# Stores of the pair products issued by ScalarE, the last table copied in halves, and four transposed groups reordered

## The diff under test

ScalarE issues the stores of chunks 0, 1 and 2 between its own copies; SyncE issues the loads only. The copy of the last small table out of PSUM is made in two halves, of 256 columns each; `grams(0)` waits for the first half and for the second before its third fill, which reuses that bank. Group 4 of chunk 1 (`FIRST_GRAM - 1`) is copied by VectorE instead of ScalarE. The transposes of group 2 of the last chunk move ahead of `layer2(1)`, those of groups 3 and 4 ahead of `gram_strip(2)`, and the copies of these groups move ahead of other work on ScalarE and VectorE.

```diff
--- before.py
+++ after.py
@@ -304,7 +304,7 @@
 
         def on_vector(n):
 
-            return n >= FIRST_GRAM and turns[n][1] % 2 == 0
+            return n == FIRST_GRAM - 1 or (n >= FIRST_GRAM and turns[n][1] % 2 == 0)
 
         def wait_placed(engine, n):
 
@@ -345,25 +345,13 @@
             sp.dma_start(b2_rep[:, :], b2_row.broadcast_to([P, H2])).then_inc(finish_in, 16)
             sp.dma_start(w3_rep[:, :], w3_row.broadcast_to([P, H2])).then_inc(finish_in, 16)
 
-            def store_pairs(c):
-                if c == 2:
-                    for j in range(BLOCKS):
-                        sp.wait_ge(pairs_in[0][j], 16)
-                sp.wait_ge(kept_act, 2 * (c + 1))
-                sp.wait_ge(kept_dve, 2 * (c + 1))
-                for strip in range(STRIPS):
-                    store_strip(sp, c, strip).then_inc(pairs_out[c], 16)
-
             def load_pairs(c):
                 sp.wait_ge(pairs_out[c], 16 * STRIPS)
                 for j in range(BLOCKS):
                     load_block(sp, c, j).then_inc(pairs_in[c][j], 16)
 
-            store_pairs(0)
-            store_pairs(1)
             load_pairs(0)
             load_pairs(1)
-            store_pairs(2)
             load_pairs(2)
             sp.wait_ge(layer1_done, M1)
             for strip in range(STRIPS - 1):
@@ -443,7 +431,8 @@
             def place_table(i):
 
                 act.wait_ge(table_used, i + 1)
-                nc.scalar.copy(feats[:, :, NG + i], looked_up_place(i)).then_inc(table_placed, 1)
+                for now in [slice(0, B)] if i < NS - 1 else [slice(0, 2 * P), slice(2 * P, B)]:
+                    nc.scalar.copy(feats[:, now, NG + i], looked_up_place(i)[:, now]).then_inc(table_placed, 1)
 
             def place_group(n):
                 act.wait_ge(group_turned, n + 1)
@@ -456,6 +445,16 @@
 
                         act.wait_ge(pairs_out[0], 16 * STRIPS)
                     keep_columns(nc.scalar.copy, c, n).then_inc(kept_act, 1)
+
+            def store_pairs(c):
+
+                if c == 2:
+                    for j in range(BLOCKS):
+                        act.wait_ge(pairs_in[0][j], 16)
+                act.wait_ge(kept_act, 2 * (c + 1))
+                act.wait_ge(kept_dve, 2 * (c + 1))
+                for strip in range(STRIPS):
+                    store_strip(act, c, strip).then_inc(pairs_out[c], 16)
 
             def keep_last(strip):
                 act.wait_ge(strip_done, strip + 1)
@@ -481,24 +480,28 @@
                 if i + 2 < NS:
                     split(i + 2)
                 for n in range(turned_by[i - 1] if i else 0, turned_by[i]):
-                    place_group(n)
+                    if not on_vector(n):
+                        place_group(n)
                 if i + 2 < NS:
                     select_last(i + 2)
                 if i == 4:
                     place_dense()
             place_group(index_of[2, 1])
             keep(0)
+            store_pairs(0)
             keep(1)
             place_group(index_of[2, 3])
+            store_pairs(1)
             keep(2)
             act.wait_ge(b1_in, 16)
             activate1(0)
+            store_pairs(2)
             keep_last(0)
             activate1(1)
             place_group(index_of[LAST, 1])
             keep_last(1)
+            place_group(index_of[LAST, 3])
             keep_last(2)
-            place_group(index_of[LAST, 3])
             keep_last(3)
             activate1(2)
             act.wait_ge(layer1_done, M1)
@@ -609,6 +612,7 @@
                 if i == 3:
                     index_last()
 
+            place_group(FIRST_GRAM - 1)
             place_group(index_of[2, 0])
             keep(0)
             place_group(index_of[2, 2])
@@ -623,11 +627,11 @@
             finish(0)
             keep_last(0)
             rectify1(1)
+            place_group(index_of[LAST, 2])
             finish(1)
             keep_last(1)
-            place_group(index_of[LAST, 2])
+            place_group(index_of[LAST, 4])
             keep_last(2)
-            place_group(index_of[LAST, 4])
             keep_last(3)
             for c in range(CHUNKS - 2, CHUNKS):
                 rectify1(c)
@@ -685,6 +689,8 @@
                     pe.wait_ge(table_placed, NS)
                     pe.wait_ge(dense_placed, 1)
                 for n in range(FILLS):
+                    if c == 0 and n == (NS - 1) % BANKS:
+                        pe.wait_ge(table_placed, NS + 1)
                     if c >= 1:
 
                         pe.wait_ge(kept_dve if n % 2 else kept_act, 2 * (c - 1) + n // 2 + 1)
@@ -785,12 +791,12 @@
             gram_strip(0)
             layer1(1, range(BLOCKS + 1))
             turn(index_of[LAST, 1])
+            turn(index_of[LAST, 2])
             layer2(1)
             gram_strip(1)
-            turn(index_of[LAST, 2])
-            gram_strip(2)
             turn(index_of[LAST, 3])
             turn(index_of[LAST, 4])
+            gram_strip(2)
             gram_strip(3)
             layer1(2, range(BLOCKS + 1))
             layer1(LAST, [0])
```

## The computation

```python
e = jnp.stack([tbl_0[ids[:, 0]], ..., tbl_25[ids[:, 25]]], axis=1)       # (512, 26, 128)
combined = jnp.concatenate([dense[:, None, :], e], axis=1)               # (512, 27, 128)
interactions = jnp.einsum('bfd,bgd->bfg', combined, combined)
pairs = interactions[:, IU0, IU1]                                        # upper triangle, 351
h = jnp.concatenate([dense, pairs, dense], axis=1)                       # (512, 607)
h = jnp.maximum(h @ W_top1 + b_top1, 0.0)                                # 512 wide
h = jnp.maximum(h @ W_top2 + b_top2, 0.0)                                # 256 wide
y = h @ W_top3                                                           # (512, 1)
```

## Baseline

| what | value |
|---|---|
| median of 3 runs | 113.12 us |
| lowest, highest | 111.55, 113.24 us |
| profiled execution: its time | 113.36 us |
| its span | 111.6 us |
| mean granted TensorE clock | 0.985 |
| busy: PE, DVE, ACT, POOL | 97.4, 62.7, 53.9, 64.1 us |

### One profiled run, no edit

How to read it: one execution, slowest core, us unless ns; L and a number is a source line. 1 busy time by engine, 2 the same in 40 slices (tenths; PEclk the granted TensorE clock), 3 DMA queues, 4 the chain that set the end, 5 groups by cost and what they waited for, 6 DMA issues and landing times.

```text
span 111.6 us, 2810 instructions
## 1 busy us (share of the span) xinstructions
PE 97.4 (87%) x1069; PEld 80.1 (72%) x1069; DVE 62.7 (56%) x141; ACT 53.9 (48%) x83; POOL 64.1 (57%) x69
## 2 busy tenths in 40 slices
PE   5988799999999999999996997750999996699990
PEld 2355588888888688888876997640998985599970
DVE  4499799899898797978702435040036036322323
ACT  4084957797889978979626232030021031312020
POOL 3778787787787877878777777777760000002000
PEclk9999999999999999999999999999599999999999
DMA  1899798858667486644446579995485211121000
GB/s 44 250 337 358 231 262 278 189 226 282 169 259 245 140 306 163 217 141 140 107 119 209 149 184 174 184 171 143 101 148 95 86 32 39 46 58 28 0 0 1
DMA packets 20701, 17.60 MB, mean 158 GB/s; under 512 B 14296, under 2 KB 15658, under 8 KB 20688
## 3 DMA queue, kind: packets, MB, share of 16 engines
q1 hardware_dynamic: 18452, 13.08, 42.4%
q0 software_dynamic: 1952, 3.95, 12.5%
q10 hardware_dynamic: 284, 0.39, 1.1%
HBM read 15.71 MB, written 1.70 MB: 156 GB/s over the span
## 4 chain that ended last, share of the span: by engine, by line
POOL 41%; PE 25%; issue 13%; DMA 8%; SPq 8%; DVE 3%; ACT 0%; ACTq 0%; DVEq 0%; POOLq 0%
POOL rows L396 41%; PE mlp L741 11%; SPq L248 6%; PE gram L756 6%; DMA pair_rows<-pairs_scratch 4%; PE gram L710 4%; DMA rows<-in_every_table,ids 3%; PE gram L741 2%; DMA ids<-in_ids_gather 2%; DVE products_last L283 1%; SPq L346 1%; PE turned L741 1%; PE turned L678 1%; DVE feats L300 1%; DVE h L592 0%
## 5 line engine op out<-in xcount | busy, mean ns | idle before, releaser
L396 POOL DMA_INDIRECT rows<-in_every_table,ids x45 | 48.1, 1069 | 14.6 <-issue 13.4
L664 PE MATMUL gram<-select,table_hi 128*128 128x512 f32 x88 | 34.5, 401 | 0.0
L664 PE MATMUL gram<-select,table_lo 128*128 128x512 f32 x88 | 33.8, 394 | 0.6 <-DVE table_lo L526 0.6
L520 DVE TENSOR_SCALAR select<-ids_rep,row_id 128x512 fp32r<-128x512 int32 x77 | 32.6, 490 | 1.3 <-DMA ids_rep<-in_ids_select 1.3
L664 PEld LDWEIGHTS gram<-select,table_lo 128*128 128x128 f32 x88 | 16.6, 188 | 4.4 <-DVE table_lo L526 1.1
L664 PEld LDWEIGHTS gram<-select,table_hi 128*128 128x128 f32 x88 | 16.5, 188 | 3.5
L446 ACT COPY feats<-gram 128x512 f32<-128x512 f32 x11 | 13.5, 1227 | 9.0 <-PE gram L664 9.0
L402 POOL DMA_INDIRECT rows<-in_every_table,ids_every x15 | 14.4, 963 | 4.6 <-issue 4.6
L526 DVE TENSOR_TENSOR table_lo<-table,mlp 128x1024 fp32r<-128x1024 f32 (+1 forms) x12 | 13.6, 1132 | 5.2 <-PE mlp L645 4.9
L421 ACT CAST table_hi<-table 128x1024 fp32r<-128x1024 f32 (+1 forms) x12 | 12.3, 1022 | 5.3 <-DMA table<-in_table_rows 5.3
L741 PE MATMUL mlp<-pair_rows,w1p 126*128 126x128 f32 (+1 forms) x72 | 10.1, 306 | 3.7 <-DMA pair_rows<-pairs_scratch 3.7
(11 more groups left out here) (55 smaller groups left out, 85.9 us busy)
## 6 DMA issues: line engine op xcount, KB each, us to landing
table<-in_table_rows SPq DMA_DIRECT2D x10, 512.0 KB, 5.9
ids_rep<-in_ids_select SPq DMA_DIRECT2D x11, 256.0 KB, 4.6
pairs_scratch<-products SPq DMA_DIRECT2D x12, 108.0 KB, 4.1
w1p<-in_w_pairs SPq DMA_DIRECT2D x3, 252.0 KB
rows<-in_every_table,ids POOLq DMA_INDIRECT x45, 4.4
table<-in_table_rows SPq DMA_DIRECT2D x2, 256.0 KB, 4.0
w1d<-in_w_dense SPq DMA_DIRECT2D x2, 256.0 KB, 2.7
w<-in_w SPq DMA_DIRECT2D x2, 256.0 KB, 3.1
```

The costliest lines, as they stand in the source:

```text
L396: pool.indirect_dma_start(rows[:, c % 2, n, :], None, every_table, bass.IndirectOffsetOnAxis(ids[:, col:col + 1], 0), element_offset=first ...
L520: nc.vector.tensor_scalar(select[i % 2][:, k, :], ids_rep[:, i % RAW, :], row_id[:, k:k + 1], None, ALU.is_equal).then_inc(select_done, 1)
L664: op = nc.tensor.matmul(looked_up_place(i), part[i % 2][:, k, :], select[i % 2][:, k, :], start=(part is table_hi and k == ks[0] == 0), st ...
```

## Measured

The edit saved 3.3% of the run time.

| | before | after |
|---|---|---|
| median of 4 runs | 113.18 us | 108.97 us |
| lowest, highest | 111.55, 114.92 us | 108.38, 109.53 us |
| profiled execution: time, span | 113.36, 111.6 us | 109.04, 107.2 us |
| ratio, 95% interval | | 0.967 [0.960, 0.975] |

The change makes the kernel faster by 3.3% (2.5 to 4.0%).

The account below looks back on a forecast made before the run. The prediction saw the end set by TensorE's 3.74 us idle before chunk 0's first-layer pair blocks and the last chunk's grams 5.18 us apart; 2.5 + 2.0 - 0.8 = 3.7 us, from 113.1 to 109.4 us, range 107.6 to 111.2.

Parts of the forecast that it names:

- The stores go out near 63.5 us, the loads begin near 70.5.: First layer of chunk 0: first store near 63.5 us, four stores about 3.8, landing 3 more, loads 70.5 instead of 73.5.
- 3.0 us, less 0.5 us: First layer of chunk 0: loads 3.0 us earlier, less 0.5 for chunk 1's stores running beside them; 2.5 us gained.
- About 1 us, helped by the halved copy and VectorE's placing.: Chunk 0's stores: the halved copy and VectorE's placing help the first store's issue, near 63.5 us, by about 1 us.
- ScalarE is held up, but has idle time there.: ScalarE in the first chunks: each set of stores holds it up about 3.7 us, but it has idle time there.
- Strip 3's gram 2.7 us after strip 1's, less 0.5 us, saves 2.0 us; 0.8 us is given back.: Last chunk: grams 2.7 us apart, not 5.18; a 0.5 us turning leaves 2.0 saved; SyncE's load chain takes back 0.8.
- The strongest way to no gain: Chunks 1 and 2 late behind blocked ScalarE, loads stretched by crowded DMA queues: first term vanishes, last loads eat second; 112.0 us.

## Looking back

### Why the prediction came out right, and where a step was off

The forecast was 109.4 us, range 107.6 to 111.2; measured were 108.97 us, from 113.18. It was the sum 2.5 + 2.0 - 0.8 = 3.7 us: 2.5 us at the first layer of chunk 0, 2.0 us in the last chunk, of which 0.8 is given back. The direction and the places hold. The total holds in part by luck, for two terms were mis-sized in opposite directions: in the profiles the first place gave 3.74 us and not 2.5, the last chunk 0.2 us and not 1.2.

**Main cause.** SyncE no longer issues eight stores, 7.54 us, ahead of the loads of chunk 0, so the first layer of chunk 0 has its data earlier and TensorE no longer waits for them. That layer ended 82.33 - 78.15 = 4.18 us earlier, of 4.4 us by which the span shrank (111.6 to 107.2); 0.22 us is the last chunk. Of the 4.18 us, 0.44 us lies ahead of the change (the look-ups ended at 57.32 instead of 57.76). The other 3.74 us has three parts:

- 1.98 us: the loads were issued 13.76 instead of 15.74 us behind the look-ups. 0.89 us of it is the head start of the grams from the halved copy and VectorE's placing. 1.09 us is the stores' new way: from the last copy of chunk 0 to the first load it took 8.31 us instead of 9.40.
- 1.52 us: the clock. Before, TensorE stood idle for 3.74 us and was then granted 0.50 of its clock, so the pair blocks took 4.46 us. With ten useless matmuls put into that idle time and nothing else changed, the clock stayed at 1.00 and they took 2.94 us.
- 0.24 us is left, less than the landing of these loads differs by itself: with the same order of stores and loads, issued 15.74 us behind the look-ups both times, the first block landed at 20.27 us in one profile and 19.58 in another.

The Trainium skill (TensorE: Matmul & The Clock Gate, Part 1: The HAM clock gate) says that the clock has two levels, and that being throttled is the default state, which activity releases. The trace agrees on the levels: the granted clock is 0.50 in the stretch behind the 3.74 us of idle time, and rose to 1.00 while TensorE worked.

**"The stores go out near 63.5 us, the loads begin near 70.5."** Measured 62.85 and 71.08 us. Four stores took ScalarE 4.82 us to issue, not 3.8. The 3 us to land was an estimate without a row; the last store landed 5.4 us after the start of its issue at 65.63. The forecast's own figures add up to 70.3 us (63.5 + 3.8 + 3), not 70.5. The step is right within 0.8 us, with the stores sooner and everything after them slower than reckoned. What it did not see is that the landing of chunk 0's stores now bounds the loads, which before was hidden behind the issue of chunk 1's.

**"3.0 us, less 0.5 us" for the first term.** This is the first mis-sized term: 3.74 us relative to the look-ups. The transfers alone, 1.98 us and the 0.24 left over, come near the 2.5 us. The piece put at nothing is the clock, 1.52 us. The profile before held it, 24 instructions in 4.46 us where the same 24 of later chunks take 2.84. It is not a fixed gain of the change: the unchanged first part of the kernel, in the run that moved only the transposes of the last chunk (the turnings), had its slow stretch on the grams of chunk 2 and ended the layer at 22.36 us; against that profile the changed kernel's 20.83 us is 1.5 us better. With stores and copy changed but the turnings left alone, the slow stretch fell on the pair blocks (5.70 us). The changed kernel's four runs lay within 1.2 us of each other and the unchanged one's within 3.4, but the changed kernel with only strip 2's loads moved ranged from 109.41 to 115.2 us. That the earlier loads make the slow stretch harmless more often is not shown.

**"About 1 us, helped by the halved copy and VectorE's placing."** The grams of chunk 0 began 0.89 us sooner behind the look-ups. Alone it brought the loads nothing (issued at 15.82 us against 15.74), because SyncE, held by its loads of weights, started the stores as late as before. The stores moved to ScalarE alone brought the layer's end forward by 1.29 us, both together, in the changed kernel, by 3.74 us. The parts do not add up: the stores alone leave the grams late, the head start alone meets a busy SyncE, and each figure of the layer's end carries the clock's chance.

**"ScalarE is held up, but has idle time there."** Only half right. With the stores alone moved, four of them held ScalarE 5.80 us, its placing came late, and the grams of chunk 2 waited 1.98 us for it and bounded the layer. In the changed kernel this wait is 0.86 us, and the grams had 0.32 us to spare. In the profile of the changed kernel with strip 2's loads moved, whose first part is the same, the stores held ScalarE 5.52 us, the wait was 2.26 us, and the layer ended at 21.14 us, 0.3 later. So the hold-up is only just hidden in the changed kernel, or not quite.

**"Strip 3's gram 2.7 us after strip 1's, less 0.5 us, saves 2.0 us; 0.8 us is given back."** The first half is right: 2.6 us instead of 5.18, less 0.44. The second is the other mis-sized term: TensorE waited 1.78 us ahead of the last layer's pair blocks. From strip 1's gram to the use of the data it was 10.7 us, not 9.9: 2.5 for copy, store and landing (reckoned 2.4), 5.7 for the seven loads' issue as reckoned, and then 2.5 us to land, where 1.8 was reckoned. TensorE was ready after 8.9 us, not 9.1. Net, the turnings brought 0.2 us: 29.05 us from the first layer's end to the end, against 29.25 with them undone, and 29.46 against 29.27 when made alone. When GpSimd's queue took three of the seven loads, the wait went and that stretch shrank to 27.39 us.

**The strongest way to no gain** (ScalarE blocked in the stores while crowded queues stretch the loads, 112.0 us) did not come. Its first half is what the kernel with only the stores moved shows: 23.28 us to the layer's end and a span of 109.7 us.

### What to carry to other kernels

When one queue's program order puts the stores of later work ahead of a load that the critical engine waits for, move the stores or the load; and check what the engine that inherits them must still do in time, since it is held for the whole issue. Look at the granted clock behind every wait of TensorE: the work after a wait can cost half again as much (here 4.46 us instead of 2.84 to 2.94), and the same matmuls elsewhere in the profile show their price at the full one. Before counting a gain on TensorE's chain, follow the other chain that leaves the same instruction (here copy, store, seven loads) and add it up to the same meeting point, for the saving ends where the slower one arrives.

### What the runs showed of the hardware

- The issue of one of these stores (27 rows of 32 floats from each of 32 partitions) took from 0.56 to 2.05 us of ScalarE in the changed kernel, with a median of 0.70, and up to 2.72 us with the stores alone moved. Four in a row took 4.82 us, and the last landed 5.4 us after its issue began. The Trainium skill (DMA: Bandwidth & Descriptors, Issuing engines are not separate DMA queues) says that issuing from several engines saves only the sequencer's time, which is usually small relative to the transfer. The median store agrees, 0.70 against 5.4 us; the four together do not.
- One program had its half-clock stretch on different work in different executions. On the pair blocks it cost 1.5 us (4.46 against 2.94 us); on the grams of chunk 2 it made them 1.6 us longer (4.99 against 3.41), but with only the turnings moved TensorE still waited 1.42 us for the first block behind them.
- The nine profiles fall into two sets by what TensorE did ahead of the grams of chunk 2. In the kernel before, in the two with extra matmuls and in the one with stores and copy changed, 1.2 to 2.0 us passed between chunk 1's grams and chunk 2's, and chunk 2's ran at the full clock. In the other five 2.6 to 4.3 us passed, with short transposes and waits for gathered rows and placings, and the grams ran for about 3 us or more at half clock. No run set this gap on purpose, so that it decides the place of the slow stretch is a reading of the traces and not shown by an experiment.
- TensorE sometimes stopped four instructions short of the end of chunk 2's grams, with no semaphore to wait for: for 1.19 us in the kernel before, and for 0.89, 1.79 and 2.83 us in three others:

```profile
74.08 0.43 PE L696 MATMUL gram<-feats 128*54 128x54 f32 x4 [2.83 <-issue]
```

This line is of the kernel with 28 extra matmuls. It happened while the DMA share was 0.7 or more, for the most part near 1, and not in every run. What TensorE lacked there was not tried and stays open.
